# First edge pass of a four-layer graph network: node attribute inside the gathered row, pair-merged scatter, and where the last pass takes its scatter targets and products

**Profile.** The page is one execution under the profiler, slowest core; times in us unless marked ns, Lnnn a source line. Parts: engine busy times, 40 slices in busy tenths (PEclk is TensorE's granted clock), DMA queues, the critical chain, the costliest instruction groups (busy, mean ns, idle before and its releaser), DMA issues. The chain is left out here.

```text
span 7860.5 us, 121749 instructions
## 1 busy us (share of the span) xinstructions
PE 6383.6 (81%) x33034; PEld 3557.1 (45%) x33034; DVE 5638.2 (72%) x10644; ACT 3051.2 (39%) x7255; POOL 3215.1 (41%) x2650
## 2 busy tenths in 40 slices
PE   7855455454487868997888697999999999999998
PEld 7832222222155558887666694333333333333332
DVE  6644444344366659997333486999999999999998
ACT  6721212122188757776544583222222222222221
POOL 6234343434477743333777202333233333333331
PEclk9977777777799988888888898999999999999999
DMA  8954444444344444454444587888888888887886
GB/s 300 339 170 117 111 118 112 118 118 115 74 65 69 69 89 160 160 165 130 69 69 68 151 299 255 270 275 280 275 280 274 278 272 277 281 280 270 274 278 209
DMA packets 765814, 1489.88 MB, mean 190 GB/s; under 512 B 177964, under 2 KB 294764, under 8 KB 765608
## 3 DMA queue, kind: packets, MB, share of 16 engines
q1 hardware_dynamic: 563960, 1214.89, 44.7%
q0 software_dynamic: 180320, 177.17, 13.3%
q10 hardware_dynamic: 21456, 96.91, 3.4%
HBM read 1182.70 MB, written 305.84 MB: 189 GB/s over the span
## 5 line engine op out<-in xcount | busy, mean ns | idle before, releaser
L1986 PE MATMUL e_acc<-e_rs,e_w 128*64 128x512 f32 x3136 | 926.8, 603 | 3.8 <-DVE e_rs L1894 3.8
L1894 DVE TENSOR_TENSOR e_rs<-e_rs,e_a 128x2048 f32<-128x2048 f32 x392 | 893.6, 2280 | 18.0 <-DMA e_rs<-e_spill_s 18.0
L474 POOL DMA_INDIRECT e_b<-table_H,e3d_gi x196 | 356.3, 1818 | 1101.0 <-PE e_front L1926 1055.9
L988 PE MATMUL e_acc<-e_ve,e_w 128*32 128x512 f32 x588 | 167.2, 1002 | 776.7 <-DVE e_ve L908 776.7
L1986 PE MATMUL e_acc<-e_rv,e_w 128*64 128x512 f32 x2352 | 781.0, 597 | 0.0
L1888 DVE TENSOR_TENSOR e_ft<-e_tb,e_a 128x1536 f32<-128x1536 f32 x392 | 686.0, 1750 | 97.1 <-PE e_tb L1971 97.1
L1995 PE MATMUL e_acc<-e_ft,e_w 128*32 128x512 f32 x4704 | 751.5, 598 | 0.0
L583 POOL DMA_INDIRECT out_x<-e_so,e_si x196 | 334.9, 1709 | 950.2 <-ACT e_so L571 744.4
L1900 DVE TENSOR_TENSOR e_rv<-e_rv,e_a 128x1536 f32<-128x1536 f32 x392 | 685.5, 1749 | 0.3 <-DMA e_rv<-e_spill_v 0.3
L1888 DVE TENSOR_TENSOR e_ft<-e_tb,e_xv 128x1536 f32<-128x1536 f32 x392 | 684.1, 1745 | 0.0
L553 DVE COPY e_si<-target_src 128x4 int32 (+1 forms) x98 | 16.0, 163 | 888.8 <-DMA table_X<-e_so,e_si 888.8
(11 more groups left out here) (199 smaller groups left out, 15324.9 us busy)
## 6 DMA issues: line engine op xcount, KB each, us to landing
e_rs<-e_spill_s SPq DMA_DIRECT2D x784, 512.0 KB, 5.1
e_rv<-e_spill_v SPq DMA_DIRECT2D x1568, 192.0 KB, 5.9
e_ev<-in_ea SPq DMA_DIRECT2D x196, 384.0 KB
table_H<-n_h ACTq DMA_DIRECT2D x98, 640.0 KB
e_es<-in_ea SPq DMA_DIRECT2D x98, 512.0 KB, 4.9
e_xv<-e_spill_v SPq DMA_DIRECT2D x196, 192.0 KB
table_AGG<-n_zero ACTq DMA_DIRECT2D x49, 648.0 KB
n_a<-table_AGG SPq DMA_DIRECT2D x98, 324.0 KB, 4.1
```

Of the source, the lines that this page charges most:

```text
L474: pool.indirect_dma_start(self.rows[at.b][:, t, 0:self.width], None, self.core.d[self.table], bass.IndirectOffsetOnAxis(ap=self.index[at.b ...
L1894: dve.tensor_tensor(RS[c % 4][:, :, :], RS[c % 4][:, :, :], A0[at.b][:, :].unsqueeze(1).broadcast_to([P, 4, GR]), ALU.mult).then_inc(ss_ma ...
L1986: ins = pe.matmul(AS[S * half:S * (half + 1), :], lhs, rhs, start=j < 2, stop=True, skip_group_check=True)
```

**Timings so far.**

| what | value |
|---|---|
| median of 3 runs | 7850.59 us (7850.24 to 7857.3) |
| profiled execution | 7862.26 us, its span 7860.5 us, mean granted clock 0.894 |
| busy share of the span | PE 81%, VectorE 72%, GpSimd 41%, ScalarE 39% |
| `edges0`, 1000 to 1600 us | PE 306.53, VectorE 259.21, ScalarE 120.84, GpSimd 244.56 us busy; PE clock 0.74; DMA share 0.42, 115 GB/s |
| gather of rows, `edges0` (L474 e_g) | 993 ns each, and some 0.30 us before the next |
| add of rows, `edges0` (L583 table_X) / convolutions (L668 table_X) | 1632 / 1630 ns each |
| spreading of rows, `edges0` (L825, L830) | 0.63 and 1.65 us in a step |
| RS product in `edges3` (L1894, VectorE, 128x2048) | 2280 ns each, 392 of them |
| GpSimd elementwise, 128x160 (L1502) | 675 ns each |
| `edges3`, GpSimd gathers and adds | 1373, 1818 and 1709 ns each, four of each a step |

**Computes.**

```python
h = relu(layernorm(x))
x = x + L0(h, edge_index, edge_attr_32, ...)         # messages from h[dst], summed at src
h = relu(layernorm(x))
x = x + L1(h, node_vec1, edge_attr_16, edge_attr_4, src, dst)   # uses node_vec1[src], node_vec1[dst]
h = relu(layernorm(x))
x = x + L2(h, node_vec1, src, dst, edge_attr_4, edge_attr_12)
h = relu(layernorm(x))
x = x + L3(h, edge_index, edge_attr_4, ...)          # messages from h[dst], summed at src
...
def L0(h, (row, col), e):
    tp = tensor_product(h[col], e, W1, W2, W3, W4)   # per edge: products of node and edge parts
    agg = segment_sum(tp @ Wm + bm, row, num_segments=N)
    return h + concat([h, agg]) @ Wu + bu
def L3(h, (row, col), e):
    agg = segment_sum(messages(h[col], e), row, N)
    u0 = einsum('nu,nv,uvw->nw', xs, a0, Wu_ss) + ...   # full bilinear products of h and agg
    ...
```

**Change tried.**

1. The first node pass writes a table `HZ` with 161 columns, the normalised row and the node's attribute, in place of `H`; it loads the attribute with the rows and one more ScalarE copy a group sets the column.
2. `edges0` gathers 161-column rows; the attribute gathers, their buffers and semaphores are gone, and ScalarE copies the column into `core.z["dst"]`.
3. `edges0` uses `PairScatter`, and GpSimd's body of step g issues the first two adds of step g-1, the gathers of step g+2, and the other two adds; before, it interleaved gathers with the adds of step g-2.
4. ScalarE spreads the rows of the next step at the start of its body.
5. `edges3` places its targets by itself, since those of `edges0` are now by pair; VectorE does it in each step.
6. In `edges3` GpSimd does the first half of the `RS` product, after VectorE's `RV` product of the same chunk; TensorE waits for the two halves apart.

```diff
@@ class Norm (rows of width D or D + 1)
-            act.activation(self.H[at.b][:, t * D:(t + 1) * D], x[:, t * D:(t + 1) * D], ACT.Relu,
+            act.activation(self.H[at.b][:, t * self.width:t * self.width + D], x[:, t * D:(t + 1) * D], ACT.Relu,
...
@@ plain_node_pass
                         sp.dma_start(X[at.rest][:, :], rows(d[src], at)).then_inc(x_in.of(at), 16)
+                        if with_agg:
+                            sp.dma_start(Z[at.rest][:, :], rows(d["Z"], at)).then_inc(x_in.of(at), 16)
...
                         ln.relu(act, p, X[p.rest])
+                        if with_agg:
+                            h = ln.H[p.b][:, :].rearrange("p (t c) -> p t c", t=TN)
+                            act.activation(h[:, :, D], Z[p.rest][:, :], ACT.Copy).then_inc(ln.h_ready.sem, 1)
...
-                        act.dma_start(rows(d["H"], p), ln.H[p.b][:, :]).then_inc(h_out.of(p), 16)
+                        act.dma_start(rows(d["HZ" if with_agg else "H"], p), ln.H[p.b][:, :]).then_inc(h_out.of(p), 16)
...
@@ edges0
-        ga = Gather(core, ctx, name, "H", "dst")
-        ZG = [sbuf(nc, ctx, f"e0_zg{b}", [P, T]) for b in range(2)]
-        z_here = core.moves("e0_z_here", T)
-        z_kept = core.count("e0_z_kept", 1)
-        sc = Scatter(core, ctx, name, "X1", "src", D, out, placing=True)
+        ga = Gather(core, ctx, name, "HZ", "dst", width=D + 1)
+        sc = PairScatter(core, ctx, name, "X1", "src", D, out, placing=True)
...
-                def fetch(at, t):
-
-                    ga.fetch(pool, at, t)
-                    if t == 0 and at.has(2):
-                        pool.wait_ge(z_kept.sem, z_kept.at(at.back(2)))
-                        apart(core, pool, at)
-                    pool.indirect_dma_start(ZG[at.b][:, t:t + 1], None, d["Z"],
-                                            bass.IndirectOffsetOnAxis(ap=ga.index[at.b][:, t:t + 1], axis=0)
-                                            ).then_inc(z_here.of(at), 16)
-
...
-                def body(at):
-                    more = at.within(-2, n)
-                    if more:
+                def body(at):
+                    if at.within(1, n):
+                        sc.add(pool, at.back(1), 0)
+                        sc.add(pool, at.back(1), 1)
+                    if at.within(-2, n):
                         pool.wait_ge(spread.sem, spread.at(at))
-                    for t in range(T):
-                        if more:
-                            fetch(at.back(-2), t)
-                        if at.within(2, n):
-                            sc.add(pool, at.back(2), t)
-                walk(pool, n, body, lag=2, ahead=2)
+                        for t in range(T):
+                            ga.fetch(pool, at.back(-2), t)
+                    if at.within(1, n):
+                        sc.add(pool, at.back(1), 2)
+                        sc.add(pool, at.back(1), 3)
+                walk(pool, n, body, lag=1, ahead=2)
...
+                    act.activation(core.z["dst"][:, bass.ds(at.g * T, T)], x[:, :, D], ACT.Copy).then_inc(spread.sem, 1)
...
                     more = not at.last(n)
+                    if more:
+                        spread_out(at.next())
                     if at.has(1):
                         finish(at.back(1))
...
-                    if at.within(-2, n):
-                        spread_out(at.back(-2))
...
-                    dve.wait_ge(z_here.of(at), z_here.at(at))
-                    apart(core, dve, at)
-                    dve.tensor_copy(core.z["dst"][:, bass.ds(at.g * T, T)], ZG[at.b][:, :]).then_inc(z_kept.sem, 1)
...
@@ edges3
-        sc = Scatter(core, ctx, name, "OUT", "src", D, [front[1], front[0]])
+        sc = Scatter(core, ctx, name, "OUT", "src", D, [front[1], front[0]], placing=True)
...
+                def products(at, c):
+
+                    pool.wait_ge(scalars_in[c % 4], scalars_at(at, c))
+                    pool.wait_ge(vv_made.sem, vv_made.at(at, c + 1))
+                    o = RS[c % 4][:, 0:2, :]
+                    pool.tensor_tensor(o, o, A0[at.b][:, :].unsqueeze(1).broadcast_to([P, 2, GR]), ALU.mult
+                                       ).then_inc(ss_made.sem, 1)
...
                     for c in range(CH):
+                        if at.within(0, n):
+                            products(at, c)
                         if c < T and more:
...
-                    dve.tensor_tensor(RS[c % 4][:, :, :], RS[c % 4][:, :, :],
-                                      A0[at.b][:, :].unsqueeze(1).broadcast_to([P, 4, GR]), ALU.mult
-                                      ).then_inc(ss_made.sem, 1)
+                    o = RS[c % 4][:, 2:4, :]
+                    dve.tensor_tensor(o, o, A0[at.b][:, :].unsqueeze(1).broadcast_to([P, 2, GR]), ALU.mult
+                                      ).then_inc(ss_too.sem, 1)
...
+                        if c == 5:
+                            sc.place(dve, at)
...
                         if k == 0:
                             pe.wait_ge(ss_made.sem, ss_made.at(at, c + 1))
+                        if k == 2:
+                            pe.wait_ge(ss_too.sem, ss_too.at(at, c + 1))
```

More of the change, by code:

```diff
@@ L229, with __init__ @@
 class Norm:
-    def __init__(self, core, ctx, name, tiles, eps, kb=HALF):
+    def __init__(self, core, ctx, name, tiles, eps, kb=HALF, width=D):
         nc = core.nc
-        self.core, self.tiles, self.eps, self.kb = core, tiles, eps, kb
+        self.core, self.tiles, self.eps, self.kb, self.width = core, tiles, eps, kb, width
         self.pairs = tiles // 2
@@ L236, in __init__ @@
         two = lambda what, shape: [sbuf(nc, ctx, f"{name}_{what}{b}", shape) for b in range(2)]
-        self.H = two("h", [P, tiles * D])
+        self.H = two("h", [P, tiles * width])
         self.HT = two("ht", [HALF if kb == HALF else P, self.chunks, 2, GR])
@@ L246, in __init__ @@
         self.inv = core.count(f"{name}_inv", 2)
-        self.h_ready = core.count(f"{name}_h_ready", tiles)
+        self.h_ready = core.count(f"{name}_h_ready", tiles + (width > D))
         self.turned = core.count(f"{name}_turned", 2 * self.chunks)
@@ L303, in turn @@
                     ins = pe.transpose(self.TP[k][0:HALF, (t % 4) * P:(t % 4 + 1) * P],
-                                       self.H[at.b][:, t * D + h * HALF:t * D + (h + 1) * HALF], self.core.eye)
+                                       self.H[at.b][:, t * self.width + h * HALF:t * self.width + (h + 1) * HALF],
+                                       self.core.eye)
                 ins.then_inc(self.turned.sem, 1)
@@ L341, in plain_node_pass @@
         zero = sbuf(nc, ctx, f"{name}_zero", [P, TN * AW])
-        ln = Norm(core, ctx, name, TN, eps, kb)
-        x_in = core.moves(f"{name}_x_in", buffers=4)
+        Z = [sbuf(nc, ctx, f"{name}_z{b}", [P, TN]) for b in range(4)] if with_agg else None
+        ln = Norm(core, ctx, name, TN, eps, kb, D + with_agg)
+        x_in = core.moves(f"{name}_x_in", 1 + with_agg, buffers=4)
         h_out = core.moves(f"{name}_h_out")
@@ L416, in _ @@
                     act.dma_start(d["AGG"][core.nodes:core.nodes + P, :], zero[:, 0:AW]).then_inc(spare_set, 16)
-                    act.dma_start(d["X3"][core.nodes:core.nodes + P, :], zero[:, 0:D]).then_inc(spare_set, 16)
-                    act.wait_ge(spare_set, 32)
+                    for table in ("X1", "X3"):
+                        act.dma_start(d[table][core.nodes:core.nodes + P, :], zero[:, 0:D]).then_inc(spare_set, 16)
+                    act.wait_ge(spare_set, 48)
                 def body(at):
@@ L734, in edges0 @@
         ev4_in = core.moves("e0_ev4_in", 4)
-        spread = core.count("e0_spread", 4)
+        spread = core.count("e0_spread", 5)
         turned = core.count("e0_turned", 4)
@@ L747, in _ @@
             def _(pool):
-                def fetch(at, t):
-                    ga.fetch(pool, at, t)
-                    if t == 0 and at.has(2):
-                        pool.wait_ge(z_kept.sem, z_kept.at(at.back(2)))
-                        apart(core, pool, at)
-                    pool.indirect_dma_start(ZG[at.b][:, t:t + 1], None, d["Z"],
-                                            bass.IndirectOffsetOnAxis(ap=ga.index[at.b][:, t:t + 1], axis=0)
-                                            ).then_inc(z_here.of(at), 16)
                 for g in (0, 1):
                     for t in range(T):
-                        fetch(At.of(g), t)
+                        ga.fetch(pool, At.of(g), t)
                 def body(at):
-                    more = at.within(-2, n)
-                    if more:
+                    if at.within(1, n):
+                        sc.add(pool, at.back(1), 0)
+                        sc.add(pool, at.back(1), 1)
+                    if at.within(-2, n):
                         pool.wait_ge(spread.sem, spread.at(at))
-                    for t in range(T):
-                        if more:
-                            fetch(at.back(-2), t)
```

(24 more changed lines are left out.)

**Estimate beforehand.** No engine was taken to be full in the first edge pass, where a loop sets the step; TensorE bounds the last pass. 7850 - 580 (first edge pass) + 10 (first node pass) = 7280 us, range 7180 to 7420.

**Effect.** Change in run time: -4.3%.

The changed kernel takes 7514.57 us (median of 4 runs, 7508.53 to 7523.95) against 7852.35 us: ratio 0.957, 95% interval 0.9553 to 0.9587. That is faster by 338 us, where 570 us was forecast; 7514.57 lies above the range of 7180 to 7420.

The account below looks back on a forecast made before the run.

Parts of the forecast that it names:

- The step before, 35.2 us: First edge pass before the change: 20.9 us of queue time and some 14 us of VectorE in series, between two attribute copies.
- The loop that remains: First edge pass after the change: merged rows, two adds, four gathers, landing, spreading, transposes to merged rows; about 23.3 us.
- Its size, 23.3 us: First edge pass: predicted step after the change, with VectorE's about 17 us inside; 49 steps save 49 x 11.9, about 580 us.
- merged rows to first add, and spreading to transposes: First edge pass: hand-overs in the loop, within the 1.5 us allowed for semaphores and busier DMA.
- two adds: First edge pass: GpSimd's two adds after the merged rows come out, 3.8 us of the loop.
- four gathers: First edge pass: GpSimd's four row gathers behind the two adds, 5.1 us of the loop.
- landing: First edge pass: the gathered rows' landing, about 1.5 us of the loop.
- spreading: First edge pass: spreading of the gathered rows, 2.4 us of the loop.
- first transposes to merged rows: First edge pass: first transposes until merged rows leave ScalarE, about 8.5 us, plus 0.5 us for two more merging matmuls.
- The last pass, counted as nothing: Last pass: TensorE's, busy 991.95 of 1000 us; relieving VectorE gains at most 10 us, counted as nothing.
- The slower case, products of 6.5 us on GpSimd: Last pass: 6.5 us products instead of 4.3 would grow GpSimd's 61 us step to about 80, total about 8200; slower 0.05.
- The first node pass, 10 us: First node pass: the wider table and the attribute loads cost perhaps 10 us.

**Why the gain was real and the size was not.**

**The main cause.** Before, in the first edge pass, GpSimd waited for VectorE's copy of the gathered attributes, the last instruction of VectorE's step, before it issued the attribute gather and the four adds that stood behind it; VectorE in turn waited for the last add of an earlier step. Adds and VectorE's work so stood in series, 34.2 us a step on average. With that wait alone moved two steps back in the kernel before (four attribute buffers in place of two, and for them loops written out four steps at a time), the pass fell to 23.2 us a step and the kernel to 7324.24 us. The change takes the wait away too, and measured 26.9 us a step and 7514.57 us: it gained 353 us in this pass by ending the wait, and gave some 4 us a step back by putting two adds, which wait for the merged rows of the step before, ahead of the gathers. With the attribute inside the row but tiles merged one by one and the adds between the gathers as before, it was 22.9 us a step and 7344.78 us; with the changed kernel's gathers ahead of all its adds it was 18.5 us and 7121.67 us.

**The step before, 35.2 us: right, but multiplied by too many.** The prediction read it from two copies in the trace, 35.2 us apart, and the median step of the pass is 35.2 us too. But the first three steps are shorter, 10.8, 21.1 and 18.8 us before and 9.8, 16.7 and 24.5 us after, and from the first group to the last there are 48 steps and not 49. At the measured median steps, 35.2 and 27.3 us, 49 steps would have saved 387 us; the pass saved 353 us. That is some 35 us of the miss.

**The loop that remains, right in kind.** The prediction named a loop from the merged rows through two adds, four gathers, their landing, the spreading and TensorE back to the merged rows. The trace after shows just these waits: in a step GpSimd waits 12.16 us for the merged rows, ScalarE 11.86 us for the gather, TensorE 8.82 us for ScalarE and VectorE 8.06 us for the transposed rows. With the gathers issued ahead of the adds the step fell to 18.5 us (7121.67 us in all).

**Its size, 23.3 us: the step that failed.** A step of the trace after, from merged rows at 1002.32 us to merged rows at 1029.57 us, took 27.25 us. That is 3.95 us more, over the pass some 190 us. By terms:

| term | forecast | measured | |
|---|---|---|---|
| merged rows to first add, and spreading to transposes | within 1.5 us of slack | 1.0 us | |
| two adds | 3.8 us | 5.7 us (1003.66 to 1009.37) | +1.9 |
| four gathers | 5.1 us | 5.6 us | +0.5 |
| landing | 1.5 us | 1.7 us | +0.2 |
| spreading | 2.4 us | 2.3 us | -0.1 |
| first transposes to merged rows | 9.0 us, with the longer merge | 11.0 us (1019.05 to 1030.01) | +2.0 |

The terms come out alike in the 36 steps in the middle of the pass: 5.8 us for the two adds and 10.9 us for the last row on average. The 1.5 us held for semaphores and a busier DMA left half a microsecond over; two terms spent eight times that. The adds were priced from a pass in which they stood beside an idle VectorE (1.63 us each). In the new order the first is issued just after VectorE starts a product of two SBUF operands and took 2.87 us, the second, beside VectorE's work on the indices, 2.23 us; the other two adds of the same step, beside an idle VectorE, took 1.6 us. The stretch on TensorE was priced from a step in which other matmuls came right before and the eight transposes took 1.09 us. That step was a favourable one: in the kernel before they took between 1.09 and 1.97 us, 1.46 us on average. In the new ring they come after TensorE has stood idle for 8 us, and took 1.96 us in nearly every step. The windows of the kernel after show the clock there (third from the end):

```profile
1011.00:1019.00 8.00, 0.00 (x0) 0.00 (x0) 1.88 (x2) 2.36 (x6) 6.53 (x5) 0.62 0.33 59
1019.00:1023.00 4.00, 3.94 (x13) 2.01 (x13) 2.05 (x2) 1.77 (x4) 0.00 (x0) 0.50 0.88 267
1023.00:1030.00 7.00, 7.00 (x38) 3.97 (x41) 4.14 (x5) 2.06 (x5) 0.00 (x0) 0.98 0.05 18
```

A clock of 0.50 is the lower level, 1.2 GHz. With the gathers moved ahead, TensorE waited about 2 us in the step shown and the same stretch ran at full clock (window of that kernel):

```profile
1017.00:1021.00 4.00, 3.83 (x16) 1.87 (x17) 3.80 (x10) 1.77 (x5) 2.81 (x2) 1.00 0.85 265
```

There the eight transposes took 1.09 us and the four matmuls after them 1.08 us, against 1.97 and 1.98 us: 1.8 of the 2.0 us of the last row of the table. Both terms are read from traces; no run changed either by itself, so their causes are argued and not shown. The Trainium skill ("TensorE: Matmul & The Clock Gate", Part 1) states two levels, 1.2 GHz when idle and 2.4 GHz when busy; the two windows agree.

**The last pass, counted as nothing: right.** TensorE was busy 991.95 us of 1000 before and 991.93 after. With the whole product back on VectorE the kernel took 7517.33 us, the same as the changed kernel's 7514.57 us.

**The slower case, products of 6.5 us on GpSimd: it did not come.** They took 2.37 us each (profile after, lines of GpSimd in the last pass). They wait for VectorE's `RV` product and so start when VectorE turns to products that read PSUM; whether that is what keeps them short no run shows, as none placed them elsewhere:

```profile
L1684 POOL TENSOR_TENSOR e_rs<-e_rs,e_a 128x1024 f32<-128x1024 f32 x130 | 308.3, 2371 | 408.2 <-DVE e_rv L1904 408.2
```

The estimate of 4.3 us, scaled by columns from 675 ns for 160 of them, was nearly double: 6.4 times the columns took 3.5 times as long, in another instruction. The Trainium skill ("GPSIMD Engine Reference", section 3.1) gives 4497 ns for a `tensor_tensor` add of 2048 float32 columns, half of which would be 2249 ns as an estimate; the trace agrees within 6%.

**The first node pass, 10 us.** In the five kernels with the wider table the first edge pass started at 434.9 to 449.0 us, in the two with the old one at 430.3 and 433.2 us: between 2 and 19 us later, in line with the forecast and too spread out to say more.

**What to carry to other kernels.**

Ask of a queue of indirect DMAs what its longest wait is and what stands behind it: here one wait on a small copy joined two halves of a step, and two more buffers of 4 columns (7324.24 us) beat the whole rewrite (7514.57 us). When a change moves transfers ahead, put first those that the next step starts from; a gather behind an add that waits for this step's result closes a ring, and moving it ahead was worth 8.4 us a step. Price each term of the new ring from rows with the same neighbours: what the other engine does in that moment, and what the engine itself did just before.

**What the runs showed of the hardware.**

How long GpSimd takes to issue an indirect add goes with what VectorE does meanwhile. In the kernel with the attribute in the row, tiles merged one by one and the old order of the queue, an add beside a VectorE product of one SBUF and one PSUM operand (L898, whose `e_t` is in PSUM) took 1.58 us, and beside products of two SBUF operands (L908, L917) 2.63 and 2.94 us:

```profile
1024.12 3.42 DVE L898 TENSOR_TENSOR e_ve<-e_ev,e_t 128x1536 f32<-128x1536 f32 x2 [0.26 <-issue]
1024.31 1.58 POOL L591 DMA_INDIRECT table_X<-e_so,e_si  x1 [3.72 <-DMA table_X<-e_so,e_si]
...
1028.06 3.42 DVE L908 TENSOR_TENSOR e_ev<-e_ev,e_xv 128x1536 f32<-128x1536 f32 x2
1028.63 2.63 POOL L591 DMA_INDIRECT table_X<-e_so,e_si  x1 [1.46 <-DMA table_X<-e_so,e_si]
...
1033.69 3.43 DVE L917 TENSOR_TENSOR e_vx<-e_xv,e_es 128x1536 f32<-128x1536 f32 x2
1033.96 2.94 POOL L591 DMA_INDIRECT table_X<-e_so,e_si  x1 [1.02 <-DMA table_X<-e_so,e_si]
```

Over the whole pass the 47 adds that lie mostly beside L898 took 1.59 us on average, the 32 beside L917 2.77 us. Gathers show the same: in the last pass they took 1373 and 1818 ns on average before, and 980 and 984 ns after, where they are issued beside VectorE products that read PSUM (`e_ft`). Before, those beside the `RS` product, whose operands are both in SBUF, took 2.4 and 2.7 us. The Trainium skill ("SBUF — State Buffer", "Who interferes with whom") says that a VectorE instruction with two SBUF inputs contends with what GpSimd reads from SBUF and not with what it only writes, and infers from this that the issue of such DMAs isn't held up by a `tensor_tensor`. The first half fits these rows if issuing such a DMA reads SBUF, which no row shows; the inference doesn't hold here, 2.94 us against 1.58, and the measurement decides.
